# GpSimd takes one head's clamp in every block, with a rearranged front, logarithm, cell steps and tail

**Trace summary.** The page is one execution under the profiler, slowest core; times in us unless marked ns, Lnnn a source line. Parts: engine busy times, 40 slices in busy tenths (PEclk is TensorE's granted clock), DMA queues, the critical chain, the costliest instruction groups (busy, mean ns, idle before and its releaser), DMA issues.

```text
span 416.0 us, 3603 instructions
## 1 busy us (share of the span) xinstructions
PE 376.3 (90%) x1196; PEld 163.8 (39%) x1196; DVE 253.2 (61%) x477; ACT 275.6 (66%) x333; POOL 27.4 (7%) x31
## 2 busy tenths in 40 slices
PE   3999999997993799999978999969999999999990
PEld 1443333443441344333434444424444444444440
DVE  0515444052267998967677979798696666185054
ACT  1577555269647999999977899968997562311015
POOL 1000000100000000300000600002100002001011
PEclk9999999999998699999996999989999999999996
DMA  8999069998808544222550582313302327663003
GB/s 268 374 424 415 17 236 352 403 407 351 373 2 291 199 165 152 103 83 94 202 202 0 204 302 101 101 26 101 102 0 91 111 102 296 220 239 154 0 0 101
DMA packets 24765, 76.61 MB, mean 184 GB/s; under 512 B 2929, under 2 KB 9250, under 8 KB 18466
## 3 DMA queue, kind: packets, MB, share of 16 engines
q1 hardware_dynamic: 23586, 75.87, 48.9%
q10 hardware_dynamic: 1152, 0.43, 0.5%
HBM read 75.22 MB, written 1.07 MB: 183 GB/s over the span
## 4 chain that ended last, share of the span: by engine, by line
PE 60%; ACT 21%; DVE 9%; issue 7%; DMA 2%; SPq 0%; ACTq 0%; DVEq 0%
PE ps L1895 16%; PE ps L1936 13%; PE ps L1753 11%; ACT arena L821 8%; ACT arena L814 8%; PE ps L1808 3%; PE ps L1777 3%; PE ps L1866 3%; DVE arena L1350 2%; PE ps L1910 2%; PE ps L1829 2%; PE ps L1831 2%; DMA xT<-in_xT 2%; PE ps L1760 1%; PE ps L1912 1%
## 5 line engine op out<-in xcount | busy, mean ns | idle before, releaser
L1895 PE MATMUL ps<-arena 128*128 128x512 f32 x384 | 178.1, 614 | 17.1 <-DVE arena L1350 16.9
L1350 DVE TENSOR_TENSOR arena<-arena,ring 128x1536 f32<-128x1536 f32 x64 | 112.6, 1760 | 11.1 <-ACT arena L821 11.1
L1895 PEld LDWEIGHTS ps<-arena 128*128 128x128 f32 x384 | 73.9, 196 | 113.2 <-issue 94.7
L821 ACT ACTIVATE arena<-arena 128x1536 f32<-128x1536 f32 x64 | 94.5, 1478 | 18.2 <-DVE arena L1336 15.8
L814 ACT ACTIVATE arena<-arena,neg_depth 128x512 f32<-128x512 f32 x112 | 74.8, 709 | 9.4 <-PE ps L1895 9.2
L1936 PE MATMUL ps<-ring,supT 128*128 128x512 f32 x128 | 57.9, 592 | 0.0
L1336 DVE TENSOR_SCALAR arena<-arena,neg_depth 128x512 f32<-128x512 f32 x80 | 37.8, 490 | 17.4 <-PE ps L1895 17.3
L1753 PE MATMUL ps<-ring,x_nat 128*128 128x512 f32 x96 | 45.1, 608 | 0.0
L734 ACT ACTIVATE arena<-ring 128x2048 fp8e4<-128x2048 f32 x16 | 30.2, 1907 | 15.8 <-DVE ring L1127 15.8
L1130 DVE TENSOR_SCALAR arena<-ring 128x2048 bf16<-128x2048 f32 x16 | 19.6, 1227 | 29.7 <-PE ps L1764 29.6
L1936 PEld LDWEIGHTS ps<-ring,supT 128*128 128x128 f32 x128 | 23.8, 190 | 27.3 <-issue 27.3
(11 more groups left out here) (156 smaller groups left out, 269.0 us busy)
## 6 DMA issues: line engine op xcount, KB each, us to landing
ring<-in_adjT SPq DMA_DIRECT2D x48, 1024.0 KB, 5.8
ring<-in_adj SPq DMA_DIRECT2D x16, 1024.0 KB, 8.2
arena<-lse_rows SPq DMA_DIRECT2D x4, 768.0 KB, 6.3
xT<-in_xT SPq DMA_DIRECT2D x1, 1024.0 KB, 6.6
arena<-in_diag_row SPq DMA_DIRECT2D x4, 256.0 KB, 5.2
x_nat<-in_x SPq DMA_DIRECT2D x1, 768.0 KB, 14.9
out<-arena SPq DMA_DIRECT2D x1, 512.0 KB, 3.3
x_nat<-in_x SPq DMA_DIRECT2D x1, 256.0 KB, 9.6
```

The source lines that it names most:

```text
L821: nc.scalar.activation(weights[:, b % ESLOT, :, :], weights[:, b % ESLOT, :, :], ACT.Exp, scale=-1.0).then_inc(S["exp_block"], 1)
L1350: V.tensor_tensor(weights[:, e, :, :], weights[:, e, :, :], adj_block.unsqueeze(1).broadcast_to([P, HEADS, BANK]), ALU.mult).then_inc(S["w ...
L1895: last = mm(ps[:, acc_bank(c), :], gat_x[:, j, h, :], weights[:, j % ESLOT, h, :], start=j == 0 and h == 0, stop=j == NB - 1 and h == HEAD ...
```

**Starting point.**

| quantity | value |
|---|---|
| median of 3 runs | 417.05 us (415.21 to 418.23) |
| the profiled execution's own time | 417.83 us |
| span of the profile | 416.0 us |
| busy: PE, ACT, DVE, POOL | 90%, 66%, 61%, 7% |
| L1895 PE, products of the blocks | x384 records, 178.1 us busy |
| L821 ACT, exponential of a block, 128x1536 | x64, mean 1478 ns |
| L814 ACT, clamp of one head, 128x512 | x112, mean 709 ns |
| L1336 DVE, clamp of one head, 128x512 | x80, mean 490 ns |
| L1350 DVE, product with the square, 128x1536 | x64, mean 1760 ns |
| L744 ACT, sums of a row tile, 128x2048 | x16, mean 1901 ns |
| L633 POOL, zeroing a diagonal, 128x128 | x16, mean 720 ns |

**Task.**

```python
def _gru_cell(x, hstate, Wih, Whh, bih, bhh):
    gi = x @ Wih.T + bih
    gh = hstate @ Whh.T + bhh
    ir, iz, inn = jnp.split(gi, 3, axis=1)
    hr, hz, hn = jnp.split(gh, 3, axis=1)
    r = jax.nn.sigmoid(ir + hr)
    z = jax.nn.sigmoid(iz + hz)
    n = jnp.tanh(inn + r * hn)
    return (1.0 - z) * n + z * hstate
def _gat_head(h, node_adj, edge_adj, W, a):
    hW = h @ W
    hp = (node_adj > 0).astype(hW.dtype) @ hW
    hm = (node_adj < 0).astype(hW.dtype) @ hW
    e_plus = jax.nn.leaky_relu(jnp.concatenate([hp, hm], axis=1) @ a, ALPHA)[:, 0]
    e_minus = jax.nn.leaky_relu(jnp.concatenate([hm, hp], axis=1) @ a, ALPHA)[:, 0]
    att = jnp.where(edge_adj > 0, e_plus[None, :], NEG_INF)
    att = jnp.where(edge_adj < 0, e_minus[None, :], att)
    att = jax.nn.softmax(att, axis=1)
    return att * edge_adj @ hW
...
node_support = node_adj_norm @ h
edge_output = _gru_cell(node_support, h, edge_Wih, edge_Whh, edge_bih, edge_bhh)
edge_support = sum(_gat_head(h, node_adj_norm, edge_adj_norm, gat_W[i], gat_a[i]) for i in range(3)) / 3
node_output = _gru_cell(edge_support, h, node_Wih, node_Whh, node_bih, node_bhh)
L0 = de[:, None] * edge_output + dn[:, None] * node_output
...
x = _layernorm(x + L0)
A = adj + I;  r = A.sum(axis=1) ** -0.5
x = _layernorm(x + (r[:, None] * A * r[None, :]) @ (x @ W.T + b))
```

**Modification.**

- GpSimd clamps head 1 of all 64 blocks, VectorE head 0 and ScalarE head 2; the exponential waits for all three. The diagonals of the squares are zeroed by GpSimd between its clamps.
- The row sums of four tiles (8 to 11) move into the stage of the signs, with loads of their own; two more come ahead of the loop, two stay in it.
- `xT` is loaded in four parts, and the gat products start when the first part is there.
- The edge cells: cell 0 is finished earlier, the logarithm comes before cell 1's updates, and cell 3's updates go into blocks 2 to 4 of the loop.
- The node cell's steps are spread over more blocks, one or two operations at a time.
- In the tail the shift of a group is done before the statistics of the next piece.

```diff
 
-FRONT = 16
 CELLS = NC * HEADS
 CELL_LAG = 3
 LOOKAHEAD = 2
+FIRST_SUMS = [8, 9, 10, 11]
 EARLY_TILES = [4, 5, 6, 7, 0, 1, 2, 3]
-SUMS_AT = {10: 1, 11: 4, 12: 7, 13: 9, 14: 11, 15: 13}
+SUMS_AT = {14: 4, 15: 9}
...
             uses.append((c - 1, "Tproj", first))
-        uses += [(c, "nH", first + 1), (c, "nR", first + 2), (c, "nI", first + 3), (c, "nZ", first + 4),
-                 (c, "Ttotal", first + 10)]
...
 
-def clamp_heads(b):
-
-    if b < NB:
-        return HEADS - 1
-    return 1
...
@@ -405,11 +404,13 @@
                              t["adjT"][g * BANK:(g + 1) * BANK, columns].rearrange("(b p) n -> p b n", p=P)).then_inc(
                                  loads[slot], 16)
 
+            x_blocks = t["x"].rearrange("(b p) f -> p b f", p=P)
+            sp.dma_start(gatW[:, :, :], t["gat_W"].rearrange("h k f -> k h f")).then_inc(S["gat_in"], 16)
+            sp.dma_start(xT[:, 0:BANK], t["xT"][:, 0:BANK]).then_inc(xT_in[0], 16)
             for dst, src in prep_loads:
                 sp.dma_start(dst, src).then_inc(S["prep_in"], 16)
-            x_blocks = t["x"].rearrange("(b p) f -> p b f", p=P)
-            sp.dma_start(xT[:, :], t["xT"]).then_inc(S["xT_in"], 16)
-            sp.dma_start(gatW[:, :, :], t["gat_W"].rearrange("h k f -> k h f")).then_inc(S["gat_in"], 16)
+            for c in range(1, NC):
+                sp.dma_start(xT[:, c * BANK:(c + 1) * BANK], t["xT"][:, c * BANK:(c + 1) * BANK]).then_inc(xT_in[c], 16)
             sp.dma_start(offdiag[:, :], t["offdiag"]).then_inc(S["offdiag_in"], 16)
             load(0, t["adjT"][0:P, :])
             sp.dma_start(x_nat[:, 0:TPC, :], x_blocks[:, 0:TPC, :]).then_inc(S["x_first"], 16)
@@ -420,11 +421,15 @@
                 if jb >= SLOTS:
                     sp.wait_ge(S["mask_mm_done"], jb - SLOTS + 1 if jb < SLOTS + RING else jb - RING + 1)
                 load(row_slot(jb), t["adjT"][jb * P:(jb + 1) * P, :])
+                if jb == SLOTS + RING - 1:
+                    for n, i in enumerate(FIRST_SUMS):
+                        sp.wait_ge(S["mask_mm_done"], RING + n + 1)
+                        load(RING + n, t["adj"][i * P:(i + 1) * P, :])
...
-            sp.wait_ge(S["mask_mm_done"], SLOTS)
             for g in range(BPG):
+                sp.wait_ge(S["first_sum"], g + 1)
                 load_square(RING + g, g, slice(0, BANK))
             for n, i in enumerate(EARLY_TILES):
...
                     load(i % RING, t["adj"][i * P:(i + 1) * P, :])
 
                 def square(c, g):
@@ -479,21 +481,16 @@
                         sp.wait_ge(S["block_done"], NB * (NC - 1) + BPG * (jb - 3 * RING + 1))
                     load(jb % RING if jb < 3 * RING else jb - 2 * RING, t["adjT"][jb * P:(jb + 1) * P, :])
 
...
             def fast():
-                for c in range(1, NC):
-                    pool.wait_ge(loads[RING + c], 16 * (c + 2))
-                    square_diagonal(RING + c, c).then_inc(S["diag_ready"], 1)
-                    power(c - 1)
+                def pool_clamp(b):
+
+                    c, j = block_of(b)
+                    if j == 0:
+                        pool.wait_ge(lse_in[c % 2], 16 * (c // 2 + 1))
+                    need(pool, S["block_done"], b - ESLOT + 1)
+                    column = HEADS * position(j) + POOL_HEAD
+                    nc.gpsimd.tensor_scalar(weights[:, j % ESLOT, POOL_HEAD, :], lse_row[:, c % 2, POOL_HEAD, :],
+                                            row_depth[:, column:column + 1], 0.0, ALU.add,
+                                            ALU.max).then_inc(S["pool_depth"], 1)
+
+                pool.wait_ge(S["bound"], 3)
+                for b in range(NB * NC):
+                    pool_clamp(b)
+                    for c in range(1, NC):
+                        if b == NB * (c - 1) + BPG * (c + 1) + 6:
+                            pool.wait_ge(loads[RING + c], 16 * (c + SQUARE_LOADS))
+                            square_diagonal(RING + c, c).then_inc(S["diag_ready"], 1)
+                    if b % NB == NB - 1 and b >= NB:
+                        power(b // NB - 1)
                 power(NC - 1)
                 final_powers(GROUPS)
 
@@ -715,34 +728,42 @@
             for dst, src in const_loads:
...
+
+            for j in range(TPC):
+                gat_rows(j)
             act.wait_ge(S["wa_mm"], 1)
             nc.scalar.activation(wa[:, 0:2 * HEADS].rearrange("p (s h) -> p s h", s=2),
                                  ps[:, 4, 0:6].rearrange("p (h s) -> p s h", s=2), ACT.Copy).then_inc(S["wa_ready"], 1)
-
...
+                    n = jb - SLOTS - 1
+                    act.wait_ge(loads[RING + n], 32)
+                    need(act, S["first_sum"], n)
+                    column_sums(FIRST_SUMS[n], RING + n, first_out).then_inc(S["first_sum"], 1)
 
             act.wait_ge(S["mask_mm_done"], NB)
             nc.scalar.activation(score_rows, ps[:, ROW_BANK, :], ACT.Copy).then_inc(S["rows_out"], 1)
             for c in range(EARLY, NC):
                 nc.scalar.activation(nsT[:, c * BANK:(c + 1) * BANK], ps[:, c, :], ACT.Copy).then_inc(S["ns_early"], 1)
 
-            def column_sums(i, slot, out):
...
-            early_sums(4, 6)
+            early_sums(4, 5)
             act.wait_ge(S["gate_ready"], 1)
             edge_out(0)
-            early_sums(6, 8)
+            edge_candidate(0)
+            early_sums(5, 8)
...
                     need(act, S["block_done"], b - ESLOT + 1)
-                    for h in range(clamp_heads(b), HEADS):
+                    for h in [SCALAR_HEAD]:
                         column = HEADS * position(j) + h
...
                 def block_exp(b):
                     act.wait_ge(S["depth"], b + 1)
+                    act.wait_ge(S["pool_depth"], b + 1)
                     act.wait_ge(S["other_depth"], b + 1)
...
 
-                edge_candidate(0)
-                sums_tile(8)
-                edge_out(1)
+                sums_tile(12)
+                sums_tile(13)
+                edge_out(1, "R")
                 log_exp(0)
+                edge_out(1, "H")
                 log_exp(1)
+                edge_out(1, "IZ")
+                lse_rows()
                 edge_candidate(1)
-                lse_rows()
                 edge_out(2)
                 edge_candidate(2)
-                edge_out(3)
-                edge_candidate(3)
-                for j in range(FRONT, NB):
-                    gat_rows(j)
-                sums_tile(9)
                 other_depths(0)
                 other_depths(1)
                 block_exp(0)
-                act.wait_ge(S["edge_vec"], EDGE_OPS * NC)
+                edge_out(3)
                 for b in range(NB * NC):
                     c, j = block_of(b)
                     if b + 1 < NB * NC:
                         block_exp(b + 1)
                     if b + LOOKAHEAD < NB * NC:
                         other_depths(b + LOOKAHEAD)
+                    if b == 3:
+                        edge_candidate(3)
+                    if b == NB:
+                        act.wait_ge(S["edge_vec"], EDGE_OPS * NC)
                     if c and j == 1:
                         support(c - 1)
                     for k, name, at in CELL_AT:
@@ -897,7 +922,7 @@
                             sums_tile(i)
                     if c > 1 and j == 2:
                         scaled_bias(c - 2)
-                    if c and j == 9:
+                    if c and j == 8:
...
                         dve.wait_ge(lse_in[c % 2], 16 * (c // 2 + 1))
                     need(dve, S["block_done"], b - ESLOT + 1)
-                    for h in range(clamp_heads(b)):
+                    for h in [VECTOR_HEAD]:
                         column = HEADS * position(j) + h
                         last = V.tensor_scalar(weights[:, j % ESLOT, h, :], lse_row[:, c % 2, h, :],
                                                row_depth[:, column:column + 1], 0.0, ALU.add, ALU.max)
...
                 def keep(c, rows):
 
-                    normalise(rows)
                     cell_was_read(dve, c, "Tproj")
                     dve.wait_ge(S["base_ready"], 3 * c + 3)
                     dve.wait_ge(S["x1_done"], TPC * (c + 1))
@@ -1417,16 +1451,22 @@
...
-                edge_gated(0)
-                edge_mixed(0)
                 dve.wait_ge(S["level_split"], 1)
                 V.tensor_scalar(unsat, ps[:, LEVEL_BANK, :], LIMIT, None, ALU.is_lt).then_inc(S["unsat_ready"], 1)
                 dve.wait_ge(S["unsat_ready"], 1)
...
                 log_guess()
                 log_better()
+                edge_gated(1)
                 edge_mixed(1)
                 edge_gated(2)
                 edge_mixed(2)
-                edge_gated(3)
-                edge_mixed(3)
                 depths(0)
...
                     if j == 0 and c > 1:
                         norm_factors(c - 2, scale_chunk[:, :])
+                    if b == 2:
+                        edge_gated(3)
+                    if b == 4:
```

(152 more changed lines are left out.)

45 lines of the change are left out of this document (22 added, 23 removed).

**Effect.** Slower: a run takes 2.8% more time than it did.

The changed kernel takes 428.59 us (median of 4 runs, 426.29 to 428.9) against 416.78 us: ratio 1.0275, 95% interval 1.023 to 1.032. It is slower by 2.8%. Its profiled execution took 426.29 us, with a span of 424.4 us.

What follows compares the result with a forecast made beforehand. ScalarE was taken to pace the loop before, VectorE plus GpSimd in turn after, at 53 us a chunk. Front, loop start, chunks and tail summed to minus 16 us, giving 402 us, range 388 to 417.

Steps and rivals of the forecast that it cites:

- taking turns with VectorE: Block loop: VectorE (1.76 + 0.48 us) plus GpSimd need 3.1 us a block, 50 us a chunk, 57 with cell-step collisions; 53 taken.
- the clamp's own length: Block loop: one GpSimd clamp estimated at 0.9 us, with four times a 0.42 us product's columns but one input.
- this way to the other side: Block loop: clamp takes 1.6 us, excludes VectorE throughout; 3.8 us a block, 61 a chunk, kernel near 430; slower 0.13.
- ScalarE stops setting the pace: Block loop: one clamp per block leaves ScalarE in chunks 1 to 3; ScalarE drops to about 2.2 us a block.
- The loop starts about 4 us earlier: Loop start at 137.29 us: about 4 us earlier, as one edge cell moves into the loop and the logarithm goes first.
- The front's products give 3 us: Front, ahead of the loop: products start 3 us before 8.55 us.
- Chunk 0 minus 6, chunks 1 and 2 minus 2 each: First three chunks of the block loop: chunk 0 shorter by 6 us, chunks 1 and 2 by 2 us each.
- Chunk 3 plus 2: Last chunk of the block loop: longer by 2 us.
- Tail minus 1: Tail, behind the loop: shorter by 1 us.

**Why the prediction was wrong.**

The forecast was 402 us. It rested on a sum: less time in the front, an earlier start of the loop, shorter first chunks because ScalarE is relieved, and GpSimd's clamp, put at 0.9 us, taking turns with VectorE in 53 us a chunk, less than the 55 before. The kernel took 428.59 us.

**The main cause of the loss is the clamp that GpSimd took over: it costs 31.3 us.** With the clamps alone put back to VectorE and ScalarE, and the rest of the change kept, the kernel took 397.31 us in place of 428.59, 4.8% faster than before; the interval of that ratio puts the cost at 27 to 36 us. The clamp alone, laid on the kernel before, made that one slower by 3.5% (432.7 us against 418.04). So the two parts of the change do not add up: the clamp costs 14.7 us in the old loop, whose middle chunks take 55 us without it, and 31.3 in the rearranged one, whose middle chunks take 49. That 397 us is close to the forecast does not make the forecast right: it is the time without the step that the forecast thought cheap.

**The step that failed first is the clamp's own length, a term that was mis-sized.** It was put at 0.9 us, from four 128x128 products of 0.42 us each, on the argument that one input would make a clamp cheaper per column. The shortest of the 64 clamps took 1.99 us, the median 2.64 us (least, median, largest ns in the changed kernel):

```profile
L655 POOL TENSOR_SCALAR arena<-arena,neg_depth x64: 1987/2643/5412, 126.4 to 351.2; 128x512 f32<-128x512 f32 x64
```

Four times the columns of a 0.42 us product would have been 1.7 us, and even that was short. The forecast named this way to the other side, with 1.6 us for the clamp and a kernel near 430 us, and gave slower a chance of 0.13. The row at hand, scaled by columns and with nothing taken off, pointed there. That this way came so near the time is in part luck: with VectorE's 1.76 and 0.48 us and full exclusion, a clamp of 1.99 us would give 4.23 us a block and 68 us a chunk, and the middle chunks took 58.9 and 58.3. Its clamp was too short and its exclusion too strict.

The Trainium skill's page GPSIMD Engine Reference, section 3.1, gives about 1.8 cycles of a 1.2 GHz clock per element as the best case of a tight loop, with 0.77 us for 512 elements measured. This clamp, of two operations, is far from that best case: it took 1.99 us at its shortest, and the measurement decides.

**The second step that failed is one that the sum left out: GpSimd works through its queue in order.** With the clamp cut to half its columns, 1.13 us at its shortest and so near the 0.9 us of the forecast, the kernel still took 414.19 us, 12 over the forecast. Behind the clamp of a chunk's last block stands the power of the chunk before. The changed kernel's timeline of VectorE and GpSimd there:

```profile
231.23 0.17 DVE L1318 TENSOR_SCALAR powers<-powers 128x4 f32<-128x4 f32 x1
...
231.48 3.10 POOL L639 TENSOR_TENSOR powers<-powers,minus_half 128x8 f32<-128x8 f32 x1 [4.22 <-DVE powers L1318]
...
234.57 1.99 POOL L655 TENSOR_SCALAR arena<-arena,neg_depth 128x512 f32<-128x512 f32 x1
```

GpSimd was done with that clamp at 227.27 and began the next one at 234.57: 4.22 us of waiting for VectorE's variances and 3.10 us of power. A clamp that the next exponential needed stood behind both. With the powers out of GpSimd's queue (a product on VectorE in their place) the kernel took 412.18 us, 16.4 less. With the half clamp and the stop left in, the middle chunks still took 56 us. Only with both did it come to 401.97 us, within 5 us of the time without GpSimd's clamp.

**The two engines hold each other up, which the forecast saw, and its price is 9 to 13 us.** GpSimd doing its clamps into a buffer that nobody reads, with the real clamps on the other engines and the powers as products on VectorE, took 410.01 us against 397.31; the first three chunks of the profiles differ by 9.2. VectorE's clamp had a median of 676 ns in place of 480. The Trainium skill's page SBUF — State Buffer, section "Who interferes with whom", says that a VectorE instruction with two inputs in SBUF contends with a GpSimd instruction that reads SBUF. GpSimd's longer clamps beside the multiplies agree with it (one every 3.11 us from 211.74 to 227.27, against 1.99 at the shortest). VectorE's own clamp, which reads one such tensor and not two, grew too.

Taken off one after the other, the 31.3 us are 16.4 for the powers in the queue (428.59 to 412.18), 2.2 for the exponential's wait for a clamp of this length (412.18 to 410.01, where the clamps are also back on two engines; this is less than either kernel's spread) and 12.7 for the two engines side by side (410.01 to 397.31). By the first three chunks of the profiles, which leave out the uncertain start of the loop, they are 12.5, 4.8 and 9.2 of 26.5. The order of removal matters, so each is good to some microseconds only.

**Point by point, by the starts in the profiles** (each time the forecast's term first, in us, minus for shorter):

- ScalarE stops setting the pace: right, and worth nothing, since its exponential then waited 65.2 us for GpSimd.
- The loop starts about 4 us earlier: VectorE's first multiply ended at 132.2 in place of 137.2, 5 us where this and the front's 3 us were to give 7. Among the profiles with the changed front it ended between 129 and 136 us, so this term is uncertain.
- The front's products give 3 us: wrong. They start at 5.37 us in place of 8.55, but the products with the row tiles begin at 25.1 in place of 23.8. Between 9 and 18 us the products stand 1.28 us apart, later 0.64 to 1.1 (by the starts of ScalarE's copies of them).
- Chunk 0 minus 6, chunks 1 and 2 minus 2 each: they were plus 6.0, plus 3.6 and plus 3.9. With the clamps put back they were minus 1.6, minus 6.0 and minus 5.3.
- Chunk 3 plus 2: it was the same. There the convolution's products lie between the blocks, TensorE was busy for all of the 48 us from 316 to 364, and GpSimd for 31.
- Tail minus 1: it was 0.1 to 0.2 shorter.

**What to carry to other kernels.**

When work goes to an engine that was nearly idle, cost one piece by a row of that engine at the same size, scaled by elements and without a discount, and count everything that is already in its queue. An engine that joins every block must keep its program order free of instructions that wait for a slower producer: here one power per chunk, 3.1 us long, cost 12 to 16 us. Bundled changes should be timed apart, and on both kernels: this one held a gain of 19.6 us and a loss of 31.3, and the same clamp cost the kernel before half as much.

**What the runs showed of the hardware.**

GpSimd's 128x512 clamp (two operations, f32) took 1.99 us at its shortest, four times VectorE's 0.48 and nearly three times ScalarE's 0.71; with 256 columns it took 1.13. Its power of 128x8 took 3.10 us three times and 1.64 once.

GpSimd and VectorE do not exclude each other wholly. From 211.74 to 227.27 us in the changed kernel GpSimd did five clamps, 3.11 us each. VectorE ran four whole multiplies of 1.75 us and six two-input cell steps of 0.7 to 1.1 us inside that time (4.5 us in all). Five clamps at 1.99 us and these would take 21.5 us one after the other, and they took 15.5. The timeline of the two:

```profile
211.74 15.53 POOL L655 TENSOR_SCALAR arena<-arena,neg_depth 128x512 f32<-128x512 f32 x5 [0.28 <-PE ps L1952]
...
213.70 1.75 DVE L1384 TENSOR_TENSOR arena<-arena,ring 128x1536 f32<-128x1536 f32 x1
...
215.37 0.91 DVE L1370 TENSOR_SCALAR arena<-arena,neg_depth 128x512 f32<-128x512 f32 x1
...
217.52 1.75 DVE L1384 TENSOR_TENSOR arena<-arena,ring 128x1536 f32<-128x1536 f32 x1
...
220.55 1.75 DVE L1384 TENSOR_TENSOR arena<-arena,ring 128x1536 f32<-128x1536 f32 x1
```

The multiplies keep their 1.75 us while VectorE's clamp grows from 0.48 to 0.91: GpSimd and the short clamp paid, not these multiplies (one at 209.55 us took 2.20). Spans on GpSimd are rough, so the start-to-start time of 3.11 us is the firmer number.

Behind a stop of GpSimd's queue TensorE ran slower for a while. In the changed kernel the six products of a block took 2.84 us at 233.11, after a first idle time of 2.24 us, and 4.29 us at 240.04, after a second one of 4.09 us. The granted clock was 1.00, the level of 2.4 GHz, from 233 to 236 us, and 0.86 and 0.80 on average from 236 to 241 and 241 to 246, so part of that time at the level of 1.2:

```profile
233.11 2.84 PE L1952 MATMUL ps<-arena 128*128 128x512 f32 x6 [2.24 <-DVE arena L1384]
240.04 4.29 PE L1952 MATMUL ps<-arena 128*128 128x512 f32 x6 [4.09 <-DVE arena L1384]
```

The products of the changed front stood 1.28 us apart at first and 0.64 to 1.1 later, with a granted clock of 1.00 in both stretches (9 to 18 and 18 to 25 us). What slowed them was not tried.
